# The first stage of an audio tower on one core: half the frequencies, normalisation on ScalarE, one tap's products on TensorE

## The chip, the core and the metric

One core of one Trainium2 chip runs the whole model of this kernel in one launch. The metric is device time in microseconds (us) of that core, the median of several runs. TensorE (PE) multiplies matrices, VectorE (DVE), ScalarE (ACT) and GpSimd (POOL) do elementwise work and reductions, and SyncE (SP) issues the DMA transfers. TensorE cannot be read from directly: its results stand in eight PSUM banks, and the other engines' data in SBUF.

## The reference, cut to what matters

The input x has 16 rows of 256 time steps and 192 channels. The change lies in the first of five parts, and in the seam to the second:

```python
h = depthwise_conv(x over time, 7 taps, SAME) + b_dw      # 192 channels
h = einsum('od,bds->bos', w_pw, h) + b_pw                  # 192 x 192
h = max_pool(relu(h), 2 over time)                         # 256 -> 128 steps
y = real(fft2(h))                                          # over 128 steps and 192 channels
h = (y - mean(y)) * rsqrt(var(y) + 1e-5) * gamma + beta    # over channels
h = h + attention(layernorm(h))                            # second part, row by row
...                                                        # three more parts, not touched
```

## The kernel before, in words

The first stage works on eight pairs of rows, pair u being rows u and u + 8. Channels lie on partitions: 128 channels of both rows in one tile (`x0`, 512 columns for two rows of 256 steps), the remaining 64 channels of both rows together in another (`x1`, 256 columns, the first row on partitions 0 to 63 and the second on 64 to 127). A pair goes through these steps:

- ScalarE makes the first tap with its bias (`a_tap`, tiles `cv`), and the product of the seventh tap (`a_last_product`, tiles `lt`).
- VectorE adds taps two to six, a chain of ten multiply-adds (`a_taps`, line L1343): 512 and 256 columns in turn.
- GpSimd adds the seventh product to both tiles (`a_last_tap`, L2089 and L2091); for pair 0 VectorE does.
- TensorE multiplies by `w_pw` (`a_pointwise`, tile `wpw`, eight products of 256 columns, into PSUM banks 0 to 3).
- VectorE pools (`a_pool`, four reductions), and ScalarE adds the bias and takes ReLU (`a_relu`, four instructions).
- TensorE makes the transform over the channels, real and imaginary parts of all 192 frequencies side by side (`a_dft_c`, tile `fd`, four products of 384 columns, banks 4 and 5). ScalarE copies the result to SBUF (`a_copy`, tiles `Z`), and TensorE multiplies by the cosine and sine matrices over time (`a_dft_t`, tile `fs`, four products of 192 columns, banks 6 and 7).
- VectorE takes mean and variance (`a_stats`). GpSimd makes 1/sqrt(var + eps) of each row by an addition and a power (`a_rstd`, L2037 and L2041). VectorE normalises out of PSUM (`a_norm`, L1413), and GpSimd multiplies by gamma and adds beta into `H` (`a_affine`, L2070 and L2073).

Each product in fp32 appears in the trace as two records, and line L580 is the helper through which most products go. No scheduler is at work: `pipelined(engine, n, unroll, ahead, stages)` writes out, for one engine, the list of stages for step t, each with a lag, and a stage with lag k does pair t - k. So the order on each engine is the order of its list, and engines meet only by semaphores: `after(engine, name, u, back, per, k)` waits until the step `name` has been done for pair u - back.

```python
pipelined(pe, B // 2, 2, 2, [(a_dft_c, 3), (a_pointwise, 2), (fold, 2), (a_dft_t, 3)])
pipelined(act, B // 2, 2, 2, [(a_copy, 3), (a_relu, 2), (fold_made, 2), (a_tap_, 0), (fold_read, 0),
                              (a_last_product, 0)])
pipelined(dve, B // 2, 2, 2, [(a_stats, 4), (b_first, 4), (a_taps, 1), (a_norm, 4), (a_pool, 2), (a_mark, 2)])
pipelined(pool, B // 2, 2, 2, [(a_rstd, 4), (a_last_tap, 1), (a_mark, 1), (a_affine, 4), (b_first, 4)])
```

Ahead of the first pair SP's queue loads, in this order, the columns, x of the first pairs, `wpw`, the identity, the attention's query and key weights (which TensorE turns and multiplies with one another, "folding": tile `held_w`, semaphore `in_fold`), the rest of x, `fd`, `fs` and the gamma and beta rows. TensorE turns the folding weights before its first pointwise.

The second stage goes row by row, from row 0 on: VectorE takes a row's statistics from `H`, GpSimd makes 1/sqrt (tiles `rsB`), VectorE normalises (`znB`), TensorE turns the row (lines L652 and L653), ScalarE copies the turned row out (`b_zT`, L1099), then come the products with `wqk`, the scores, softmax and values. Between them GpSimd makes a piece of a weight for a later part in every turn (`w_low`, L2051) and, in turn 2, packs the query and key weights of the third part (`pack_heads`, L2110). Rows 6 and 14, and 7 and 15, come from pairs 6 and 7.

## Time and profile before

| | |
|---|---|
| median of 3 runs | 712.59 us (712.52 to 712.72) |
| the profiled execution | 712.9 us, span 711.0 us, mean granted TensorE clock 0.965 |
| TensorE busy | 636.9 us (90% of the span) |
| VectorE busy | 482.3 us (68%) |
| ScalarE busy | 379.3 us (53%) |
| GpSimd busy | 239.7 us (34%) |

The span is what the trace shows from the first to the last instruction, and 1.9 us of the execution lie around it. The shares are means over five parts of very different kinds. The first stage takes up the first 87 us or so, and the seam to the second the 20 us after that. So the shares of the whole span say little about either, and both have to be read in their own windows.

### The profile page before, as it was taken

How to read it: one execution, taken by the hardware profiler on the slowest of the kernel's cores; microseconds unless marked ns; L12 is line 12 of the kernel's file. 1: busy time of each engine (PE TensorE's matmuls, PEld its weight loads, DVE VectorE, ACT ScalarE, POOL GpSimd, SP SyncE). 2: the span in 40 equal slices, each digit the busy share in tenths (PEclk: the TensorE clock that was granted, in tenths of full speed). 3: DMA queues.
4: the chain of work that ended last, by engine and by line, in shares of the span. 5: the costliest groups of instructions: out<-in, count | busy, mean ns of one | idle time of the engine just before them, and what ended most of it. 6: DMA issues, size and time to landing. Idle time of an engine off the chain costs nothing. (4 is left out here: it accounts for less than half of the span.)

```text
span 711.0 us, 13421 instructions
## 1 busy us (share of the span) xinstructions
PE 636.9 (90%) x4221; PEld 546.2 (77%) x4230; DVE 482.3 (68%) x1261; ACT 379.3 (53%) x1025; POOL 239.7 (34%) x443
## 2 busy tenths in 40 slices
PE   3988869978999988999999999999999999999635
PEld 2666669967787776888999998898789888997422
DVE  7899557757767762233375153766878789968896
ACT  3544234457788785333352235526672657385644
POOL 0388755656887775145400010001100100101111
PEclk9999989989999999999999999999999999999865
DMA  6800022200100100300000000000000000000000
GB/s 215 333 1 0 8 49 44 47 8 16 24 15 14 21 8 17 110 1 1 1 1 1 1 0 1 1 1 0 1 0 1 24 1 1 2 1 24 1 23 22
DMA packets 30607, 18.49 MB, mean 26 GB/s; under 512 B 23834, under 2 KB 28632, under 8 KB 30168
## 3 DMA queue, kind: packets, MB, share of 16 engines
q1 hardware_dynamic: 30552, 17.80, 8.7%
q8 instruction: 29, 0.48, 0.3%
q14 instruction: 26, 0.21, 0.1%
HBM read 16.22 MB, written 1.57 MB: 25 GB/s over the span
## 5 line engine op out<-in xcount | busy, mean ns | idle before, releaser
L580 PE MATMUL PS<-WD,G 128*128 128x192 f32 x960 | 165.2, 327 | 0.0
L580 PE MATMUL PS<-X,WU 128*128 128x512 f32 (+1 forms) x720 | 153.4, 365 | 3.5 <-ACT G L1163 1.4
L580 PEld LDWEIGHTS PS<-WD,G 128*128 128x128 f32 x960 | 155.6, 190 | 0.9
L1163 ACT ACTIVATE G<-PS,cols 128x512 f32<-128x512 f32 (+1 forms) x144 | 88.3, 617 | 113.5 <-PE PS L580 111.9
L580 PEld LDWEIGHTS PS<-X,WU 128*128 128x128 f32 x720 | 120.0, 188 | 28.1 <-ACT G L1163 4.2
L1133 ACT ACTIVATE E<-PS,nmC 128x128 f32<-128x128 f32 x192 | 67.5, 400 | 4.3 <-DVE nmC L1562 4.3
L2142 POOL TENSOR_TENSOR E<-E,rdC 128x512 f32<-128x512 f32 x48 | 49.1, 1041 | 24.2 <-DVE rdC L1575 21.6
L2227 POOL TENSOR_SCALAR rsF<-rsF 128x1 f32<-128x1 f32 x16 | 4.0, 247 | 145.6 <-ACT q2F L1288 145.6
L1343 DVE SCALAR_TENSOR_TENSOR cv<-x,cols,cv 128x512 f32<-128x512 f32 x80 | 44.4, 628 | 8.7 <-ACT cv L1039 8.6
L1133 ACT ACTIVATION_READ_ACCUMULATOR E<-PS,nmC 128x1 f32 x192 | 46.0, 240 | 0.0
L1343 DVE SCALAR_TENSOR_TENSOR H<-PS,comb,H 128x192 f32<-128x192 f32 x64 | 23.7, 410 | 31.9 <-PE PS L580 31.5
L2037 POOL TENSOR_SCALAR rs_group<-mv_group 128x4 f32<-128x4 f32 (+1 forms) x9 | 2.1, 232 | 115.6 <-DVE mv_group L1766 77.2
L764 PE MATMUL PS<-ident,E 128*128 128x128 f32 x192 | 31.0, 287 | 7.7 <-POOL E L2142 7.4
L1346 DVE TENSOR_TENSOR X<-PS,X 128x192 f32<-128x192 f32 (+3 forms) x40 | 15.7, 418 | 30.0 <-ACT X L1168 24.6
L764 PEld LDWEIGHTS PS<-ident,E 128*128 128x128 f32 x192 | 22.0, 146 | 14.0 <-POOL E L2142 7.3
L2217 POOL TENSOR_SCALAR gsF<-mvF 128x4 f32<-128x4 f32 (+1 forms) x5 | 1.0, 197 | 91.3 <-DVE mvF L1885 91.3
L580 PE MATMUL PS<-cv,wpw 128*128 128x256 f32 x128 | 30.0, 389 | 0.0
L580 PEld LDWEIGHTS PS<-cv,wpw 128*128 128x128 f32 x128 | 25.1, 197 | 5.1
L2051 POOL TENSOR_TENSOR WU<-raw,WU 128x240 f32 (+1 forms) x32 | 22.3, 697 | 11.5 <-ACT WU L1031 11.4
L580 PE MATMUL PS<-zTC,wqkC 128*128 128x128 f32 x192 | 25.4, 284 | 0.6 <-DVE kTC L1346 0.6
L1063 ACT ACTIVATE hT<-hp,cols 128x128 f32<-128x128 f32 x16 | 6.5, 403 | 34.3 <-DVE hp L1394 34.3
L580 PE MATMUL PS<-kTC,qTC 32*128 32x128 f32 x384 | 21.6, 293 | 3.4 <-ACT E L1133 3.4
(266 smaller groups left out, 1369.5 us busy)
## 6 DMA issues: line engine op xcount, KB each, us to landing
raw<-in_w_ffn SPq DMA_DIRECT2D x32, 120.0 KB, 2.6
WD<-in_w_ffn SPq DMA_DIRECT2D x1, 2880.0 KB, 16.4
x<-in_x0b SPq DMA_DIRECT2D x1, 1572.0 KB, 6.6
rows<-in_rows SPq DMA_DIRECT2D x1, 1314.0 KB, 11.2
out<-H SPq DMA_DIRECT2D x3, 384.0 KB, 2.6
MIX<-in_w_in SPq DMA_DIRECT2D x1, 1024.0 KB, 5.1
x<-in_x1b SPq DMA_DIRECT2D x1, 786.0 KB, 8.0
x<-in_x0a SPq DMA_DIRECT2D x1, 524.0 KB, 3.5
```

What stands on the lines that cost most here:

```text
L580: return nc.tensor.matmul(o, l, r, start=start, stop=stop, **kw)
L764: last = pe.transpose(PS[:, 4 + r % 2, j * T:(j + 1) * T], c["E"][u.slot][:, 4 * r + j, :], ident[:, :])
L1063: act.activation(a["hT"][i][:, 0, :], a["hp"][i][:, 0, :], ACT.Relu, bias=col("b_pw", 0))
L1133: last = act.activation(c["E"][i][:, k, :], PS[:, j, g * T:(g + 1) * T], ACT.Exp, bias=c["nm"][i][:, k:k + 1], scale=-1.0, accum_out=c["su ...
L1163: act.activation(q["G"][:, m, 0:size * T], up_bank(m)[:, 0:size * T], ACT.Gelu, bias=cols[:, HB + w * HCH + m:HB + w * HCH + m + 1]).then_ ...
L1343: return dve.scalar_tensor_tensor(out=o, in0=i0, scalar=sc, in1=i1, op0=op0, op1=op1, **kw)
L1346: return dve.tensor_tensor(o, i0, i1, op)
L2037: pool.tensor_scalar(tmp, src, eps, None, ALU.add).then_inc(s[sem + "_a"], 1)
L2051: pool.tensor_tensor(WU[:, :, 1, bass.ts(u.v, PIECE)], raw[u.slot][:, :, :], WU[:, :, 0, bass.ts(u.v, PIECE)].bitcast(F32), ALU.subtract). ...
L2142: pool.tensor_tensor(e, e, c["rd"][u.slot][:, 4 * r:4 * r + 4].rearrange("p (h one) -> p h one", one=1) .to_broadcast([128, 4, T]), ALU.mu ...
L2217: pool.tensor_scalar(S[0], var, 1.0 + EPS_RMS, EPS * EPS_RMS, ALU.mult, ALU.add).then_inc(s["f_rs_a"], 1)
L2227: pool.tensor_scalar(rs[:, 7:8], rs[:, 0:1], 1.0 / BH, EPS_RMS, ALU.mult, ALU.add).then_inc(s["f_ms"], 1)
```

## The change

The input h of the transform is real, so the 192 frequencies over the channels hold only 97 different ones: the others are their conjugates. `fd` now has real and imaginary parts of 97 frequencies, and a product over the channels has 194 columns instead of 384. Over time, the lower 96 columns of y come as before from cosine and sine. The upper 96 read the same `Z` from column 96 down to column 1, with the sine negated (ScalarE makes the negated matrix once). Both rows of a pair share one PSUM bank for y, and there are two such banks in turn.

The normalisation moves from VectorE to ScalarE (`a_norm`, one activation with scale and bias for each row). For that, GpSimd makes for both rows of a pair at once var + eps, minus the mean, the power, and their product, four small instructions in place of four.

The pointwise product is regrouped: output channels 0 to 127 of both rows lie in one bank (`full`), the remaining 64 of both rows together in another (`rest`). One product has 512 columns and eight have 256. The seventh tap of the last 64 channels is no longer made on ScalarE and added on GpSimd: TensorE multiplies the input `x1`, moved by six steps, by weights that hold the tap's factor (`wt` and a part of `wpw`, made once by GpSimd). For these channels VectorE adds taps two to five, ScalarE and GpSimd do the sixth, so VectorE's chain has nine multiply-adds. Pooling is one reduction of 512 columns and one of 256, and ReLU is two instructions.

The order changes in three places. On ScalarE the first tap of the next pair stands ahead of the ReLUs. The products over the channels wait for both ReLUs at once. And 1/sqrt, normalisation, gamma and beta of pairs 6 and 7 leave the first stage and are done in turns 1 to 4 of the second, with the packing of the head weights moved from turn 2 to turn 5. On SP's queue `wpw` comes in six loads instead of three, and `fd` in three instead of one.

The diff, cut to its core:

```diff
+            for r, k, at, c0, c1 in ((slice(0, 128), 0, 0, 0, 128), (slice(0, 64), 1, 0, 0, 128), (slice(64, 128), 2, 0, 0, 128),
+                                     (slice(0, 128), 0, 192, 128, C), (slice(0, 64), 1, 192, 128, C),
+                                     (slice(64, 128), 1, 256, 128, C)):
+                sp.dma_start(A["wpw"][r, k, at:at + c1 - c0], d["wpw"][r, k and 1, c0:c1]).then_inc(s["in_pw"], 16)
...
+            half_spectrum = d["fd"].rearrange("p k (h c) -> p k h c", h=2)[:, :, :, 0:C // 2 + 1]
+            for r, k in ((slice(0, 128), 0), (slice(0, 64), 1), (slice(64, 128), 2)):
+                sp.dma_start(A["fd"][r, k, :, :], half_spectrum[r, k and 1, :, :]).then_inc(s["in_dft"], 16)
+            sp.dma_start(A["fs"][:, 0:2, :], d["fs"]).then_inc(s["in_dft"], 16)
...
             def a_pointwise(u):
+                cv0, cv1, w = a["cv0"][u.slot], a["cv1"][u.slot], a["wpw"]
+                full, rest = PS[:, 2 * u.slot, :], PS[:, 2 * u.slot + 1, 0:S]
+                last_tap = a["x1"][:, u.v, TAPS - 1:TAPS - 1 + S]
+                if u.lo == 0:
+                    pe.wait_ge(s["w_tap"], 2)
                 after(pe, "last_tap", u, per=2)
+                after(pe, "pooled", u, back=2, per=2, k=1)
+                mm(full, w[:, 0, 0:128], cv0[:, :, :], True, False)
                 for p in range(2):
-                    bank = PS[:, 2 * u.slot + p, :]
-                    after(pe, "pooled", u, back=2, per=2, k=p + 1)
-                    for m in range(2):
-                        o, k = bank[:, m * S:m * S + S], slice(m * 128, m * 128 + 128)
-                        mm(o, a["wpw"][:, 0, k], a["cv0"][u.slot][:, p, :], True, False)
-                        last = mm(o, a["wpw"][:, 1 + p, k], a["cv1"][u.slot][:, :], False, True)
-                    last.then_inc(s["pointwise"], 1)
+                    o = full[:, p * S:(p + 1) * S]
+                    mm(o, wt[:, p, :], last_tap, False, False)
+                    last = mm(o, w[:, 1 + p, 0:128], cv1[:, :], False, p == 1)
+                last.then_inc(s["pointwise"], 1)
+                after(pe, "pooled", u, back=2, per=2, k=2)
+                mm(rest, w[:, 0, 192:320], cv0[:, 0, :], True, False)
+                mm(rest, w[:, 0, 128:256], cv0[:, 1, :], False, False)
+                mm(rest, w[:, 2, 192:320], last_tap, False, False)
+                mm(rest, w[:, 1, 192:320], cv1[:, :], False, True).then_inc(s["pointwise"], 1)
...
+                h0, h1 = a["hT"][2 * u.slot], a["hT"][2 * u.slot + 1]
+                after(pe, "relu", u, per=2)
                 for p in range(2):
-                    h = a["hT"][2 * u.slot + p]
-                    after(pe, "relu", u, per=2, k=p + 1)
+                    o = PS[:, 4 + p, 0:C + 2]
                     after(pe, "z_copied", u, back=1, per=2, k=p + 1)
-                    mm(PS[:, 4 + p, 0:2 * C], h[:, 0, :], a["fd"][:, 0, :], True, False)
-                    mm(PS[:, 4 + p, 0:2 * C], h[:, 1, :], a["fd"][:, 1, :], False, True)\
-                        .then_inc(s["dft_c"], 1)
+                    mm(o, h0[:, p, :], a["fd"][:, 0, :, :], True, False)
+                    mm(o, h1[:, 0, :], a["fd"][:, 1 + p, :, :], False, True).then_inc(s["dft_c"], 1)
...
+                    pe.wait_ge(s["fold_read"], 6)
+                y = PS[:, 6 + u.slot, 0:2 * C].rearrange("p (s c) -> p s c", s=2)
+                low, high = y[:, :, 0:C // 2], y[:, :, C // 2:C]
+                cos, sin, minus_sin = (a["fs"][:, k, :] for k in range(3))
+                up, down = slice(0, C // 2), slice(C // 2, 0, -1)
+                after(pe, "z_copied", u, per=2)
+                after(pe, "y_normed", u, back=2, per=2)
+                mm(low, cos, a["Z"][:, :, 0, up], True, False)
+                mm(low, sin, a["Z"][:, :, 1, up], False, True)
+                mm(high, cos, a["Z"][:, :, 0, down], True, False)
+                mm(high, minus_sin, a["Z"][:, :, 1, down], False, True).then_inc(s["dft_t"], 1)
...
+                k = TAPS - 2
                 act.activation(a["lt1"][:, :], a["x1"][:, u.v, k:k + S], ACT.Copy,
                                scale=cols[:, TAP + TAPS + k:TAP + TAPS + k + 1]).then_inc(s["last_product"], 1)
...
+                i = 2 * u.slot
+                after(act, "dft_c", u, back=2, per=2)
+                after(act, "pooled", u, per=2, k=1)
+                act.activation(a["hT"][i][:, :, :], a["hp"][i][:, :, :], ACT.Relu, bias=col("b_pw", 0)).then_inc(s["relu"], 1)
+                after(act, "pooled", u, per=2, k=2)
+                act.activation(a["hT"][i + 1][:, 0, :], a["hp"][i + 1][:, 0, :], ACT.Relu, bias=col("b_pw", 1))\
+                    .then_inc(s["relu"], 1)
...
+            def a_norm(u):
+                for p in range(2):
+                    i, rs = 2 * u.slot + p, a["rs"][u.slot]
+                    after(act, "a_nb", u)
+                    after(act, "h_A", u, back=2, per=2, k=p + 1)
+                    act.activation(a["yn"][i][:, :], PS[:, 6 + u.slot, p * C:(p + 1) * C], ACT.Identity,
+                                   bias=rs[:, 3, p:p + 1], scale=rs[:, 1, p:p + 1]).then_inc(s["y_normed"], 1)
...
-            pipelined(act, B // 2, 2, 2, [(a_copy, 3), (a_relu, 2), (fold_made, 2), (a_tap_, 0), (fold_read, 0),
-                                          (a_last_product, 0)])
-            phase_end(act, "act", 1)
+                    act.copy(Bm["wqk"][:, :, :], PS[:, 6, :].rearrange("p (k c) -> p k c", k=2)).then_inc(s["fold_read"], 1)
+                    act.wait_ge(s["in_dft"], 16 * 4)
+                    act.mul(a["fs"][:, 2, :], a["fs"][:, 1, :], -1.0).then_inc(s["fold_read"], 1)
+
+            pipelined(act, B // 2, 2, 2, [(a_copy, 3), (a_mark, 3), (a_tap_, 0), (a_relu, 2), (fold_made, 2), (not_last(a_norm), 4),
+                                          (fold_read, 0), (a_last_product, 0)])
...
+                                     (only(2, lambda: a_norm(sixth)), 0), (only(3, lambda: a_norm(seventh)), 0)], behind=2)
...
+                    if k == TAPS - 2:
+                        break
...
+                for k, width in ((0, 2 * S), (1, S)):
+                    after(dve, "pointwise", u, per=2, k=k + 1)
+                    after(dve, "relu", u, back=2, per=2, k=k + 1)
+                    dve.tensor_reduce(a["hp"][i + k][:, 0:2 - k, :].rearrange("p s t -> p (s t)"),
+                                      PS[:, i + k, 0:width].rearrange("p (t two) -> p t two", two=2), AX.X, ALU.max)\
+                        .then_inc(s["pooled"], 1)
...
-            pipelined(dve, B // 2, 2, 2, [(a_stats, 4), (b_first, 4), (a_taps, 1), (a_norm, 4), (a_pool, 2), (a_mark, 2)])
+            pipelined(dve, B // 2, 2, 2, [(a_stats, 4), (b_first, 4), (a_taps, 1), (a_pool, 2), (a_mark, 2)])
...
+            pool.tensor_scalar(wt[:, :, :], a["wpw"][:, 1:3, 0:128], cols[:, k:k + 1], None, ALU.mult).then_inc(s["w_tap"], 1)
+            pool.tensor_scalar(a["wpw"][:, 2, 192:320], a["wpw"][:, 1, 192:320], cols[:, k:k + 1], None, ALU.mult)\
+                .then_inc(s["w_tap"], 1)
...
+                rs = a["rs"][u.slot]
+                mean, var = (a["mv"][u.slot][:, :, k] for k in range(2))
+                after(pool, "y_normed", u, back=2, per=2)
+                after(pool, "a_mv", u, per=2, nop=True)
+                pool.tensor_scalar(rs[:, 0, :], var, EPS, None, ALU.add).then_inc(s["a_rs_a"], 1)
+                pool.tensor_scalar(rs[:, 2, :], mean, -1.0, None, ALU.mult).then_inc(s["a_minus"], 1)
+                after(pool, "a_rs_a", u)
+                pool.tensor_tensor(rs[:, 1, :], rs[:, 0, :], expo[:, 0:1].to_broadcast([128, 2]), ALU.pow)\
+                    .then_inc(s["a_rstd"], 1)
+                after(pool, "a_minus", u)
+                after(pool, "a_rstd", u, nop=True)
+                pool.tensor_tensor(rs[:, 3, :], rs[:, 2, :], rs[:, 1, :], ALU.mult).then_inc(s["a_nb"], 1)
...
-            pipelined(pool, B // 2, 2, 2, [(a_rstd, 4), (a_last_tap, 1), (a_mark, 1), (a_affine, 4), (b_first, 4)])
+            pipelined(pool, B // 2, 2, 2, [(not_last(a_rstd), 4), (a_last_tap, 1), (a_mark, 1), (not_last(a_affine), 4), (b_first, 4)])
...
-            pipelined(pool, B, 2, 2, [(from_second(b_rstd), 0), (only(2, pack_heads), 0), (only(B - 2, lambda: c_rstd(first)), 0),
+            pipelined(pool, B, 2, 6, [(from_second(b_rstd), 0), (only(1, lambda: a_rstd(sixth)), 0),
+                                      (only(2, lambda: a_affine(sixth)), 0), (only(3, lambda: a_rstd(seventh)), 0),
+                                      (only(4, lambda: a_affine(seventh)), 0), (only(5, pack_heads), 0), (only(B - 2, lambda: c_rstd(first)), 0),
```

On ScalarE, for one pair in the middle of the stage, stood these rows before (`cv00` and `cv10` take the first tap, `lt` the last product, `hT` the ReLUs):

```order
L1071 COPY Z0<-PS 128x384 [waits dft_t,dft_c]
L1071 COPY Z1<-PS 128x384 [waits dft_t,dft_c]
L1063 ACTIVATE hT0<-hp0,cols 128x128 [waits dft_c,pooled]
L1064 ACTIVATE hT0<-hp0,cols 64x128
L1063 ACTIVATE hT1<-hp1,cols 128x128 [waits dft_c,pooled]
L1064 ACTIVATE hT1<-hp1,cols 64x128
L1039 ACTIVATE cv00<-x0,cols 128x512 [waits pointwise]
L1041 ACTIVATE cv10<-x1,cols 128x256
L1048 ACTIVATE lt0<-x0,cols 128x512 [waits last_tap]
L1050 ACTIVATE lt1<-x1,cols 128x256
```

And these rows stand there now:

```order
L1094 COPY Z<-PS 128x194 [waits dft_c,dft_t]
L1094 COPY Z<-PS 128x194 [waits dft_c]
L1061 ACTIVATE cv00<-x0,cols 128x512 [waits pointwise]
L1063 ACTIVATE cv10<-x1,cols 128x256
L1085 ACTIVATE hT0<-hp0,cols 128x256 [waits pooled,dft_c]
L1087 ACTIVATE hT1<-hp1,cols 128x128 [waits pooled]
L1102 ACTIVATE yn0<-PS,rsA0 128x192 [waits h_A,a_nb]
L1102 ACTIVATE yn1<-PS,rsA0 128x192 [waits h_A,a_nb]
L1070 ACTIVATE lt0<-x0,cols 128x512 [waits last_tap]
L1073 ACTIVATE lt1<-x1,cols 128x256
```

The two taps have moved ahead of the ReLUs and wait for the pointwise product alone, four ReLUs have become two, and the two normalisations stand between them and the last product.

On GpSimd, at the end of the first stage and the start of the second, stood these rows before (`rsA`, `yn` and `H` belong to pairs of the first stage, `rsB1` to row 1 of the second, `WU` is the weight piece):

```order
L2037 TENSOR_SCALAR rsA2<-mvA2 128x1 [waits a_mv]
L2041 TENSOR_TENSOR rsA2<-rsA2,expo 128x1 [waits a_rs_a]
L2037 TENSOR_SCALAR rsA3<-mvA3 128x1 [waits a_mv]
L2041 TENSOR_TENSOR rsA3<-rsA3,expo 128x1 [waits a_rs_a]
L2070 TENSOR_TENSOR yn2<-yn2,rows 128x192 [waits y_normed]
L2073 TENSOR_TENSOR H<-yn2,rows 128x192 [waits a_gamma]
L2070 TENSOR_TENSOR yn3<-yn3,rows 128x192 [waits y_normed]
L2073 TENSOR_TENSOR H<-yn3,rows 128x192 [waits a_gamma]
L2037 TENSOR_SCALAR rsB1<-mvB1 128x1 [waits phase_pool,b_mv,phase_dve,phase_pe,phase_act]
L2041 TENSOR_TENSOR rsB1<-rsB1,expo 128x1 [waits b_rs_a]
L2051 TENSOR_TENSOR WU<-raw0,WU 128x5x48 [waits w_hi]
```

Now the queue has these rows from row 1's 1/sqrt on, and the same again two turns later for pair 7:

```order
L2070 TENSOR_SCALAR rsB1<-mvB1 128x1 [waits phase_pool,b_mv,phase_dve,phase_pe,phase_act]
L2074 TENSOR_TENSOR rsB1<-rsB1,expo 128x1 [waits b_rs_a]
L2101 TENSOR_SCALAR rsA0<-mvA0 128x2 [waits y_normed,a_mv]
L2102 TENSOR_SCALAR rsA0<-mvA0 128x2
L2104 TENSOR_TENSOR rsA0<-rsA0,expo 128x2 [waits a_rs_a]
L2108 TENSOR_TENSOR rsA0<-rsA0 128x2 [waits a_minus,a_rstd]
L2084 TENSOR_TENSOR WU<-raw0,WU 128x5x48 [waits w_hi]
L2070 TENSOR_SCALAR rsB0<-mvB0 128x1 [waits b_mv]
L2074 TENSOR_TENSOR rsB0<-rsB0,expo 128x1 [waits b_rs_a]
L2117 TENSOR_TENSOR yn0<-yn0,rows 128x192 [waits y_normed]
L2120 TENSOR_TENSOR H<-yn0,rows 128x192 [waits a_gamma]
L2084 TENSOR_TENSOR WU<-raw1,WU 128x5x48 [waits w_hi]
```

Row 1's 1/sqrt no longer stands behind pairs 6 and 7; their work has moved in behind the 1/sqrt of rows 1 to 4.

## Rows read from the trace of the kernel before

**Rows 1.** Windows: length, each engine's busy time (count), granted clock, DMA share, GB/s.

```profile
30.12:66.91 36.79, 31.35 (x129) 23.00 (x128) 34.52 (x82) 17.25 (x41) 27.75 (x38) 1.00 0.07 28
...
90.80:97.60 6.80, 4.51 (x19) 4.42 (x20) 2.02 (x6) 1.49 (x5) 4.54 (x10) 0.50 0.19 42
```

**Rows 2.** VectorE's timeline: start, length, work, idle before and its releaser.

```profile
30.12 5.38 DVE L1343 SCALAR_TENSOR_TENSOR cv<-x,cols,cv 128x512 f32<-128x512 f32 x10 [0.23 <-ACT cv L1039]
...
48.34 5.72 DVE L1343 SCALAR_TENSOR_TENSOR cv<-x,cols,cv 128x512 f32<-128x512 f32 x10 [0.65 <-ACT cv L1039]
53.98 0.85 DVE L1413 TENSOR_SCALAR yn<-PS,mvA,rsA 128x192 f32<-128x192 f32 x2
54.76 0.41 DVE L1392 TENSOR_REDUCE hp<-PS 128x128 f32<-128x256 f32 x1
...
56.08 0.62 DVE L1402 BATCH_NORM_STATS2 stA<-PS 128x6 f32<-128x192 f32 x2
...
57.63 5.71 DVE L1343 SCALAR_TENSOR_TENSOR cv<-x,cols,cv 128x512 f32<-128x512 f32 x10 [0.65 <-ACT cv L1039]
```

**Rows 3.** ScalarE's timeline from the ReLUs to the last product.

```profile
55.53 0.40 ACT L1063 ACTIVATE hT<-hp,cols 128x128 f32<-128x128 f32 x1 [4.98 <-DVE hp L1394]
...
56.79 0.80 ACT L1039 ACTIVATE cv<-x,cols 128x512 f32<-128x512 f32 x1
57.50 0.59 ACT L1041 ACTIVATE cv<-x,cols 128x256 f32<-128x256 f32 x1
57.99 0.71 ACT L1048 ACTIVATE lt<-x,cols 128x512 f32<-128x512 f32 x1
```

**Rows 4.** TensorE's timeline, the three pieces of one step.

```profile
46.99 2.85 PE L580 MATMUL PS<-fd,hT 128*128 128x384 f32 x8
49.67 3.62 PE L580 MATMUL PS<-cv,wpw 128*128 128x256 f32 x16
54.60 1.54 PE L580 MATMUL PS<-Z,fs 128*128 128x192 f32 x8 [1.31 <-DVE yn L1413]
```

**Rows 5.** GpSimd's timeline.

```profile
48.43 1.11 POOL L2073 TENSOR_TENSOR H<-yn,rows 128x192 f32<-128x192 f32 x1
...
49.99 0.93 POOL L2041 TENSOR_TENSOR rsA<-rsA,expo 128x1 f32<-128x1 f32 x1
...
53.81 1.38 POOL L2089 TENSOR_TENSOR cv<-cv,lt 128x512 f32<-128x512 f32 x1 [1.45 <-DVE cv L1343]
...
55.83 0.59 POOL L2070 TENSOR_TENSOR yn<-yn,rows 128x192 f32<-128x192 f32 x1
```

**Rows 6.** The seam: timelines of ScalarE, GpSimd and TensorE.

```profile
86.85 0.37 ACT L1099 COPY zTB<-PS 128x256 f32<-128x256 f32 x1 [1.30 <-PEq L479]
...
107.52 0.37 ACT L1099 COPY zTB<-PS 128x256 f32<-128x256 f32 x1 [0.47 <-PE PS L653]
...
88.95 0.59 POOL L2070 TENSOR_TENSOR yn<-yn,rows 128x192 f32<-128x192 f32 x1
...
91.39 0.22 POOL L2037 TENSOR_SCALAR rsB<-mvB 128x1 f32<-128x1 f32 x1
...
92.23 0.69 POOL L2051 TENSOR_TENSOR WU<-raw,WU 128x240 fp32r<-128x240 f32 x1
...
93.09 0.48 PE L652 MATMUL PS<-ident,znB 128*128 128x128 f32 x1 [4.59 <-DVE znB L1430]
```

**Rows 7.** Timelines of SP and TensorE, and a DMA issue (last: landing time).

```profile
10.23 0.59 SPq L487 DMA_DIRECT2D x<-in_x0b  x1
10.87 0.42 SPq L487 DMA_DIRECT2D x<-in_x1b  x1
...
11.72 1.97 PE L615 MATMUL PS<-ident,held_w 128*128 128x128 f32 x8 [11.72 <-DMA held_w<-in_cols]
...
x<-in_x1b SPq DMA_DIRECT2D x1, 786.0 KB, 8.0
```

**Rows 8.** A group by shape from a later stage (last: busy, mean ns).

```profile
L2041 POOL TENSOR_TENSOR rs_group<-rs_group,expo 128x2 f32<-128x2 f32 x2 | 1.5, 728 | 0.2
```

117 lines of the change are left out of this document (45 added, 72 removed).

## The prediction

> **What bounds the kernel now.** I read the windows by stage first, then one round of the first stage engine by engine, then the seam between the first and second stage. From 30.12 to 66.91 us, which is four rounds (one round is one pair of batch rows), VectorE is busy 34.52 of 36.79 us, TensorE 31.35, GpSimd 27.75, ScalarE 17.25, all at full clock [rows 1]. The stage is VectorE's. One of its rounds goes from 48.34 to 57.63: a chain of ten multiply-adds, two normalisations, four max-pools at 0.33 from start to start, statistics, and 0.65 of waiting for ScalarE's first tap [rows 2]. That wait has a plain cause: ScalarE makes the next pair's first tap behind its four ReLUs, and the ReLUs sit 4.98 until VectorE has pooled [rows 3]. TensorE has three pieces per pair: the products over channels, 2.68 from 46.99 to 49.67 (0.17 less than their 2.85, which counts the end of the last), the pointwise ones, 3.62 and so 3.45 less that end, or 0.43 for one of eight, and those over time, 1.54 and so 1.37 (1.34 by the rate of the first, which have twice the columns), with 1.31 of waiting for VectorE's normalisation of the PSUM bank [rows 4]. GpSimd waits 1.45 for the chain, so it works 7.84 of 9.29 [rows 5]. No engine of the four has much room: that decides what the change can be worth.
>
> At the seam TensorE waits 4.59 for the normalised row 1, since GpSimd first finishes 1/sqrt, gamma and beta of pairs 6 and 7, and turns to row 1 at 91.39 [rows 6]. TensorE's granted clock is 0.50, that is 1.2 GHz, from 90.80 to 97.60, against 1.00 (2.4 GHz) in the rounds [rows 1]: it fell in this wait. From the copy of row 0's turn (86.85) to that of row 5 (107.52) there are 20.67 us [rows 6].
>
> **The opening.** Six loads replace three for `wpw`, all ahead of the identity, the folding weights and the rest of x on SP's queue. An issue takes up to 0.64 there, from 10.23 to 10.87 [rows 7], so three more make 1.8 to 1.9. The last part of x landed 8.0 after its issue at 10.87 [rows 7], at 18.9; now at about 20.7. TensorE's first work (11.72 [rows 7]) is 1.8 later too, but the taps of pairs 0 and 1 hide that. What is late next: ScalarE's tap of pair 2 now stands ahead of ReLU 0 and waits for x. From 20.7: tap 1.20 (0.71 + 0.49), ReLUs 0.75 (the four of 128 columns take 0.31 each from 55.53 to 56.79, 512 columns take 0.71; so 0.44 estimated for 256, and 0.31) [rows 3], products over the channels 1.3, pointwise 4.3, products over time 1.3 (both worked out below), statistics 0.9, five hand-offs of 0.1: the chain of pair 3 starts at about 31.0 instead of 30.12. I take **+1.0**. Below: +0.3 if the loads land where they did (bandwidth, not issue, sets them); above: +2, if the 388-byte pieces of `fd` land a microsecond after ReLU 0. Memsets, the two products for `wt` on GpSimd (1.38 bounds each, the add of 512 columns [rows 5]) and the negated sine on ScalarE (0.31 for 128 columns [rows 3]) cost nothing while the folding weights, for which TensorE waits until 11.72, and x are still to land; without that cover they are 3 together.
>
> **A round.** VectorE: the chain at 30.12, ahead of the first gamma/beta instruction, is 5.38 [rows 2], or 1.08 for a pair of pieces; of five 256-wide ones one goes, between a third (its share of the columns) and half of that, taken 0.43: 4.95. Two normalisations go (0.78, 53.98 to 54.76). Four pools (1.32, to 56.08) become one of 512 and one of 256 columns; 0.33 for the small one, between 0.33 and 0.66 for the large, taken 0.60: 0.93. Statistics stay at 0.90. That is 6.8. But GpSimd and VectorE get in each other's way: the add that starts at 48.43 beside a chain takes 1.11, its like at 55.83 beside pools 0.59, and the chain that had the first beside it takes 5.72, and the one without 5.38 [rows 2, 5]. So far one of the four gamma/beta instructions meets a chain. With only 1.9 us per round outside it, and GpSimd's last tap (2.0) filling those, all four will: 4 x 0.34 = 1.36, and the round is 8.15. With 0.1 of hand-off: **8.25**.
>
> The Trainium skill, page "SBUF — State Buffer", section "Who interferes with whom", speaks against this part of the change: a VectorE instruction with two SBUF inputs and a GpSimd instruction that reads SBUF contend for a shared port, and whoever comes second is blocked for the whole instruction of the other. By that rule each of the four could cost the chain its full 0.59, and a round would be 9.15; the trace shows 0.34 for the one meeting it has.
>
> The other loops of a round: ScalarE and TensorE, from the end of a pointwise to the next: tap 1.20, ReLUs 0.75, products over channels 1.3 (half of the 2.68, as 194 columns stand for 384), pointwise 10 units of 256 columns at 0.43 instead of 8 = 4.3, three hand-offs: 7.85. The products over time (four of 192 columns as before, 1.3) lie under tap and ReLUs. These 7.85 are the lower bound of the round. GpSimd: 7.84, plus 3 x 0.52 for the three newly met adds, minus one power of 0.93, plus a small instruction of about 0.7: 9.2, the upper bound. ScalarE has 17.25 of 36.79 in use; the two normalisations (about 0.49 each, as a tap of 256 columns [rows 3]) are hidden as long as the round is above 5. I stay with VectorE's 8.25, since the 0.34 is measured in this very loop. Four rounds to the chain of pair 7: 33.0 instead of 36.79, **-3.8** (-5.4 at 7.85, 0 at 9.2).
>
> **The tail** from that chain to row 0's turn, 19.94 now (66.91 to 86.85 [rows 1, 6]): chain and pools 7.2, ReLUs and two hand-offs 0.9, TensorE 1.3 + 4.3 + 1.3 + 1.3, copies of Z and hand-offs 0.9, last product 1.3, turn and copy 0.7: 19.2, taken 19.3, **-0.6** (-1.5 to 0).
>
> **The seam.** 1/sqrt and gamma/beta of pairs 6 and 7 leave GpSimd's queue ahead of row 1 and come back in turns 1 to 4 of the second stage, the packing of heads moves to turn 5. So the 4.59 goes, and GpSimd becomes what is late: in its queue behind each deferred step stand the next rows' 1/sqrt, for which VectorE, then TensorE wait. From row 0's copy: 1.3, an estimate, until row 1's statistics are there; turns 1 and 3 each 0.84 (row's 1/sqrt, 91.39 to 92.23), 1.65 (the four small instructions, three at 0.31 and the power 0.73), 0.69 (weight piece) = 3.2 [rows 6, 8]; turns 2 and 4 0.84, 2.44 (four adds and products, 88.95 to 91.39 [rows 6]), 0.69 = 4.0; in turn 2 another 1.1, because the adds wait for ScalarE's normalisation at the end of its turn; then row 5's 0.84 and 0.7 to its copy. 1.3 + 3.2 + 5.1 + 3.2 + 4.0 + 1.5 = 18.3; packing in turn 5 stands behind row 5's 1/sqrt but ahead of its weight piece, taken 0.5: 18.8 instead of 20.67, **-1.8**. It holds at full clock: the longest pause of TensorE in this chain is some 2 us, against 4.59. If the clock falls all the same, I put it at 1.0: of TensorE's 4.51 of work in the window at half clock [rows 1] about half would be saved at full, and about half of that lies on the path. Below: -3.2, if the wait of 1.1 and the packing hide. Above: +2.5, see rivals.
>
> **Sum:** +1.0 - 3.8 - 0.6 - 1.8 = -5.2 against the profiled execution, 712.9 (span 711.0 and 1.9 around it). The median of the runs is 712.59, 0.3 lower; so 707.4. Nothing after row 5 changes, and no transfer there was issued early enough to hold it.
>
> **Rivals.**
> *The port sets the round* (12%). If all adds cost GpSimd 0.52, its 9.2 is the round. For it: GpSimd's 7.84. Against: an add right behind a delayed one starts when the chain has just been let through, and the small instructions are no more than before. Rounds 0, opening +1.0, tail 0, seam -1.8: 711.8. The rule of the Trainium skill's page named above would bring this about.
>
> *The seam takes it back* (9%). If each of turns 1 to 4 waits once more across engines, as turn 2 does, 3 x 1.1, and the clock falls (1.0): seam +2.5 instead of -1.8: 711.7.
>
> *Backward streams are slow* (7%, the slower side). The upper 96 channels read Z from column 96 down to 1. No row here shows a product that reads backward; I price it like a forward one. TensorE has 0.4 per round to spare (7.85 against 8.25). The two backward products are 0.65 per pair; at four times that they add 1.95 to the loop, if tap and ReLUs don't cover them: rounds of 9.8, +2.4 in four; the tail has two pairs of them (+3.9 - 0.6), the opening one (+2.0 + 1.0); seam -1.8: 719.5. It ends even, 5.2 given back, from a factor of about two and a half; at two it costs some 3 and the change is still faster.
>
> **Chances and range.** The forecast 72%, by itself 704.8 to 710.1 (rounds at 7.85 and a seam of -2.8 give -7.8, rounds at 8.6 with an opening of +1.5 and the seam at -1.0 give -2.5); with the seam at -3.2 its low end is 704.4. A difference under 0.2%, 1.4 us, is what a measurement here can't tell from no change. Half of the first two rivals lies in that band, half below it. Faster 0.82, same 0.11, slower 0.07. The range goes from that low end to the first two rivals, **704.4 to 711.9**, and leaves out the third.
>
> **What would show it.** After: rounds between starts of VectorE's chains of 7.8 to 8.6 and no wait for the first tap; adds of gamma and beta often near 1 us and chains of about 6.3 for nine pieces; pair 3's chain at 30.5 to 31.5; TensorE's four products over time 1.3 per pair (more than 1.5: backward costs); row 0's turn at 82 to 84; no 4.6 wait, but several of 1 to 2 behind GpSimd, granted clock 1.00 there. Wrong it would be above all by the port, whose price rests on a single meeting per round.

## The result and the profile after

The changed kernel takes 708.8 us (median of 5 runs, 708.27 to 709.77) against 712.59 for the kernel before on the same chip (5 runs, 711.99 to 713.31): a ratio of 0.9953, 95% interval 0.9942 to 0.9964. It is 3.8 us faster where 5.2 were forecast. The profiled execution is the highest of the five (709.77, span 707.8, mean granted clock 0.965). The same kernel ran once more among the experiments (`c_after`: 707.88, ratio 0.9941, 0.9927 to 0.9955, profiled at 707.33 with a span of 705.5). So there are two traces of it, and stages that differ between them show what no edit did.

Between the marks that the prediction used (VectorE's chain of pair 3, that of pair 7, ScalarE's copies of the turned rows 0 and 5, the span's end), in us:

| stage | before | forecast | after | same kernel again |
|---|---|---|---|---|
| opening, to pair 3's chain | 30.12 | +1.0 | 32.20 (+2.08) | 31.22 (+1.10) |
| four rounds | 36.79 | -3.8 | 32.91 (-3.88) | 32.92 (-3.87) |
| tail, to row 0's copy | 19.94 | -0.6 | 19.54 (-0.40) | 19.55 (-0.39) |
| seam, to row 5's copy | 20.67 | -1.8 | 20.91 (+0.24) | 20.09 (-0.58) |
| all that follows, unchanged code | 603.5 | 0 | 602.2 (-1.2) | 601.7 (-1.8) |
| sum | 711.0 | -5.2 | -3.2 | -5.5 |

The four rounds together came out as forecast, to 0.1. The seam didn't. The opening is late, by a different amount in each execution.

The windows of the changed kernel answer to [rows 1]: the four rounds, then the seam, and a microsecond of the opening (busy time of PE, PEld, DVE, ACT and POOL, granted clock, DMA share, GB/s).

```profile
32.20:65.11 32.91, 29.28 (x140) 24.50 (x141) 31.59 (x63) 17.05 (x40) 27.35 (x37) 1.00 0.07 28
...
84.30:105.00 20.70, 14.87 (x90) 13.28 (x88) 10.64 (x48) 8.18 (x27) 14.53 (x32) 0.84 0.24 49
...
16.00:17.00 1.00, 1.00 (x3) 0.45 (x2) 1.00 (x4) 1.00 (x4) 0.00 (x0) 1.00 1.01 415
```

VectorE works 31.59 of 32.91, still the fullest engine. Its timeline, against [rows 2], shows the first chain, before gamma and beta set in, the wait at the end of the first round, and a whole steady round:

```profile
32.20 4.95 DVE L1383 SCALAR_TENSOR_TENSOR cv<-x,cols,cv 128x512 f32<-128x512 f32 x9
...
39.35 0.63 DVE L1442 BATCH_NORM_STATS2 stA<-PS 128x6 f32<-128x192 f32 x2 [0.95 <-PE PS L589]
...
48.15 6.55 DVE L1383 SCALAR_TENSOR_TENSOR cv<-x,cols,cv 128x512 f32<-128x512 f32 x9
54.62 1.01 DVE L1434 TENSOR_REDUCE hp<-PS 128x256 f32<-128x512 f32 x2
55.56 0.61 DVE L1442 BATCH_NORM_STATS2 stA<-PS 128x6 f32<-128x192 f32 x2
56.09 0.35 DVE L1447 BATCH_NORM_AGGREGATE mvA<-stA 128x2 f32<-128x6 f32 x2
56.36 6.57 DVE L1383 SCALAR_TENSOR_TENSOR cv<-x,cols,cv 128x512 f32<-128x512 f32 x9
```

No row of the steady round has a wait: the 0.65 for the first tap is gone. This round is 8.21, from start to start 6.47 for the chain, 0.94 for the pools, 0.80 for the statistics. The four rounds differ: 7.98, 7.97, 8.21 and 8.75. In the first, VectorE waits for TensorE, and the last holds 0.53 of row 0's statistics for the second stage. GpSimd in the steady round, against [rows 5]:

```profile
47.85 0.72 POOL L2138 TENSOR_TENSOR cv<-cv,lt 128x256 f32<-128x256 f32 x1
48.53 1.03 POOL L2117 TENSOR_TENSOR yn<-yn,rows 128x192 f32<-128x192 f32 x1
49.65 0.66 POOL L2120 TENSOR_TENSOR H<-yn,rows 128x192 f32<-128x192 f32 x1
...
53.02 1.19 POOL L2104 TENSOR_TENSOR rsA<-rsA,expo 128x2 f32<-128x2 f32 x1
54.35 0.41 POOL L2108 TENSOR_TENSOR rsA<-rsA 128x2 f32<-128x2 f32 x1
54.84 1.26 POOL L2136 TENSOR_TENSOR cv<-cv,lt 128x512 f32<-128x512 f32 x1
```

It doesn't wait either: the last tap starts 0.08 after the small instructions, where it waited 1.45 before. Products and adds alternate between 1.03 and 0.66, so of four only two are near 1 us. TensorE's timeline, against [rows 4, 7] and, from 84 us on, the wait of [rows 6]:

```profile
13.42 1.97 PE L633 MATMUL PS<-ident,held_w 128*128 128x128 f32 x8 [13.42 <-DMA held_w<-in_cols]
...
16.89 1.06 PE L589 MATMUL PS<-x,wt 128*128 128x256 f32 x2
17.74 1.06 PE L589 MATMUL PS<-cv,wpw 128*128 128x256 f32 x2
...
20.79 0.59 PE L589 MATMUL PS<-x,wpw 128*128 128x256 f32 x2
21.22 0.59 PE L589 MATMUL PS<-cv,wpw 128*128 128x256 f32 x2
21.65 2.48 PE L589 MATMUL PS<-held_w 128*128 128x256 f32 x8
...
53.76 1.47 PE L589 MATMUL PS<-Z,fs 128*128 128x192 f32 x8
...
87.57 0.33 PE L674 MATMUL PS<-ident,znB 128*128 128x128 f32 x1 [1.27 <-DVE znB L1463]
87.73 0.35 PE L675 MATMUL PS<-ident,znB 128*128 128x128 f32 x1
89.18 1.22 PE L589 MATMUL PS<-zTB,qTB 128*128 128x128 f32 x4 [1.10 <-ACT qTB L1144]
```

The four products over time, two of them reading backward, take 1.47, against 1.54 before. In the opening a product of 256 columns takes 0.85 from start to start at 16.89 and 0.43 from 20.79 on. ScalarE shows what that costs, and then the seam:

```profile
21.92 0.81 ACT L1061 ACTIVATE cv<-x,cols 128x512 f32<-128x512 f32 x1 [4.30 <-PE PS L589]
...
84.65 0.37 ACT L1138 COPY zTB<-PS 128x256 f32<-128x256 f32 x1 [2.86 <-PEq L486]
88.47 0.39 ACT L1053 CAST WU<-raw 128x240 fp32r<-128x240 f32 x1 [3.44 <-DMA raw<-in_w_ffn]
88.76 0.36 ACT L1144 COPY qTB<-PS 128x256 f32<-128x256 f32 x1
89.03 0.38 ACT L1138 COPY zTB<-PS 128x256 f32<-128x256 f32 x1
...
98.54 0.91 ACT L1102 ACTIVATE yn<-PS,rsA 128x192 f32<-128x192 f32 x2 [0.71 <-POOL rsA L2108]
...
105.56 0.37 ACT L1138 COPY zTB<-PS 128x256 f32<-128x256 f32 x1 [0.63 <-PE PS L675]
```

Pair 2's tap is released by TensorE's first pointwise at 21.92, not by x. At the seam a cast of the first raw weight piece (`raw`) holds ScalarE 3.44; row 0's q copy and row 1's copy stand behind it, though TensorE had turned row 1 by 88.08. The piece's transfer was issued only at the end of the first stage. SyncE's timeline has that issue, and the six loads of `wpw`; they take 3.45, so TensorE starts at 13.42 instead of 11.72:

```profile
2.11 3.45 SPq L501 DMA_DIRECT2D wpw<-in_wpw  x6
...
84.61 1.25 SPq L557 DMA_DIRECT2D raw<-in_w_ffn  x2
```

### The profile page after: what moved, and what is told of

Same layout as the page of the kernel before. It is cut to its first block and busy times, and to the rows that moved or that the text cites. A ratio compares the mean times of both kernels' runs of the same rounds, so it can differ in the third digit from the quotient of the medians.

```text
span 707.8 us, 13390 instructions
## 1 busy us (share of the span) xinstructions
PE 634.8 (90%) x4246; PEld 548.9 (78%) x4246; DVE 473.7 (67%) x1222; ACT 378.7 (53%) x1026; POOL 241.2 (34%) x445
## 5 line engine op out<-in xcount | busy, mean ns | idle before, releaser
L1383 DVE SCALAR_TENSOR_TENSOR cv<-x,cols,cv 128x512 f32<-128x512 f32 (+1 forms) x72 | 45.8, 706 | 4.8 <-ACT cv L1061 4.8
L589 PE MATMUL PS<-cv,wpw 128*128 128x256 f32 (+1 forms) x96 | 30.7, 430 | 0.0
L2084 POOL TENSOR_TENSOR WU<-raw,WU 128x240 fp32r<-128x240 f32 (+1 forms) x32 | 22.4, 700 | 7.4 <-ACT WU L1053 7.3
L589 PEld LDWEIGHTS PS<-zTC,wqkC 128*128 128x128 f32 x192 | 24.0, 201 | 0.8 <-ACT zTC L1160 0.8
L1595 DVE TENSOR_REDUCE nmC<-PS 128x8 f32<-128x1024 f32 x16 | 19.6, 1225 | 6.5 <-PE PS L589 6.2
```

Source lines behind the costliest of these rows:

```text
L589: return nc.tensor.matmul(o, l, r, start=start, stop=stop, **kw)
L1383: return dve.scalar_tensor_tensor(out=o, in0=i0, scalar=sc, in1=i1, op0=op0, op1=op1, **kw)
L1595: dve.tensor_reduce(c["nm"][u.slot][:, 0:8].rearrange("p (j g) -> p j g", j=2), PS[:, 0:2, :].rearrange("p j (g t) -> p j g t", g=4), AX.X ...
L2084: pool.tensor_tensor(WU[:, :, 1, bass.ts(u.v, PIECE)], raw[u.slot][:, :, :], WU[:, :, 0, bass.ts(u.v, PIECE)].bitcast(F32), ALU.subtract). ...
```

## Theories

**A (rounds).** VectorE's chain, slowed by GpSimd on the way to SBUF, sets the round. Rival: GpSimd sets it, or the TensorE-ScalarE loop. **B (opening).** The three extra issues make it late. Rival: x does, or TensorE's slow first products. **C (seam).** The late raw piece holds ScalarE, and the clock falls behind it. Rival: GpSimd's queue with the deferred work. **D (parts).** Which of the edits pay: deferral, order of taps, the seventh tap on TensorE, the normalisation on ScalarE. Half the frequencies and the regrouped pointwise, pools and ReLUs weren't taken back by themselves in any run.

The kernels ran in three groups, each beside the kernel before on its chip: 712.79 (first four), 712.60 (next four), 712.12 (last four). Ratios are to that.

## Experiments on the opening and the seam

The numbers are those of the order in which the kernels ran; the diffs are against the changed kernel.

**1. The three loads for the channels above 128 behind the folding weights** (`in_pw2` is a semaphore of their own, on which GpSimd and the first product of `rest` wait):

```diff
-                                     (slice(0, 128), 0, 192, 128, C), (slice(0, 64), 1, 192, 128, C),
-                                     (slice(64, 128), 1, 256, 128, C)):
...
+            for r, k, at, c0, c1 in ((slice(0, 128), 0, 192, 128, C), (slice(0, 64), 1, 192, 128, C),
+                                     (slice(64, 128), 1, 256, 128, C)):
+                sp.dma_start(A["wpw"][r, k, at:at + c1 - c0], d["wpw"][r, k and 1, c0:c1]).then_inc(s["in_pw2"], 16)
             load(A["x0"][:, 2:8], "x0b", "in_x")
```

> The changed kernel with three of the six loads of wpw (those of the last 64 output channels) moved behind the folding weights on SP's queue, so that only three stand ahead of them as before the change. If the three extra issues are what makes the opening late (TensorE's first work at 13.42 instead of 11.72, pair 3's chain at 32.20 instead of 30.12), TensorE starts at 11.7, the first pointwise ends about 2 us earlier, then the rest of x, which still lands near 20.9, is what is late: pair 3's chain at 31.0 to 31.4, time about 708.8 - 1.0 = 707.8. If something else holds the opening (the two more units of the pointwise at the low clock, fd, ScalarE's order), the chain stays at 32.0 to 32.2 and the time at 708.8.

709.49 (6 runs), ratio 0.9956 (0.9939 to 0.9972): nothing gained, for a reason that neither theory named. TensorE did start at 11.70 and was through pointwise 0 before x landed. ScalarE and TensorE then:

```profile
20.79 0.81 ACT L1066 ACTIVATE cv<-x,cols 128x512 f32<-128x512 f32 x1 [4.89 <-DMA x<-in_x1b]
```

```profile
22.93 1.50 PE L591 MATMUL PS<-fd,hT 128*128 128x194 f32 x5 [1.13 <-ACT hT L1092]
```

The tap now waits for x, and TensorE for the ReLU behind it. After that pause the clock is at its lower level, as the window shows, and pair 3's chain starts at 32.73.

```profile
24.00:26.00 2.00, 2.00 (x6) 1.54 (x5) 2.00 (x5) 1.01 (x4) 0.00 (x0) 0.50 1.00 301
```

So a TensorE that starts earlier is not enough: x stands next, as the prediction had it. In this kernel x is still behind all six loads, and no run loads it earlier.

**2. The first two raw pieces loaded ahead of the stage's end.**

```diff
+            for i in range(2):
+                sp.dma_start(raw[i][:, :, :], w_ffn[:, :, bass.ts(i, PIECE)]).then_inc(s[f"in_w{i}"], 16)
             ended(1)
             def load_piece(u):
+                if isinstance(u.v, int) and u.v < 2:
+                    return
```

> The changed kernel with the first two weight pieces of the second stage (raw) loaded during the first stage, instead of at its end. If their landing (issued 84.61, landed 88.44) is what makes ScalarE copy row 1's turn late (89.03, while TensorE had turned it at 88.1), row 1's copy comes at about 88.1, TensorE's pause of 1.10 goes, its clock stays up or falls for a shorter time, and row 5's copy comes at 103.0 to 104.6 instead of 105.56: time 706.8 to 707.9. If GpSimd's queue with the deferred work sets the seam, row 5's copy stays within 0.5 of 105.56 and the time within 0.5 of 708.8.

708.78 (ratio 0.9949, 0.9935 to 0.9963): nothing gained. Row 1's copy comes 3.39 after row 0's instead of 4.38, row 2's 3.12 after that instead of 4.82, and the clock is at 0.97 over the 14 us up to 96. But row 3's still comes 5.71 after row 2's (5.50 in the changed kernel), row 4's 4.24 after that instead of 2.48, and the seam is 20.42. ScalarE's timeline shows what row 3 waits for:

```profile
94.75 0.92 ACT L1107 ACTIVATE yn<-PS,rsA 128x192 f32<-128x192 f32 x2 [1.11 <-POOL rsA L2113]
95.55 0.37 ACT L1143 COPY zTB<-PS 128x256 f32<-128x256 f32 x1
```

The normalisation of pair 7 stands ahead of row 3's copy and waits for GpSimd. Then the clock falls there:

```profile
96.00:102.00 6.00, 6.00 (x25) 5.91 (x26) 2.52 (x10) 1.31 (x5) 4.74 (x10) 0.50 0.23 41
```

So 2.7 were gained by row 2 and 2.2 lost again up to row 5, 1.8 of them in row 4, at the lower clock. The raw piece was the first thing late, GpSimd's queue the next, and the clock falls without a late piece too.

**3. No deferral**: pairs 6 and 7 end in the first stage and the packing stays in turn 2.

```diff
-  (not_last(a_norm), 4)            +  (a_norm, 4)
-  (not_last(a_rstd), 4)            +  (a_rstd, 4)
-  (not_last(a_affine), 4)          +  (a_affine, 4)
-  (only(1, ...a_rstd(sixth)), 0) ... (only(4, ...a_affine(seventh)), 0), (only(5, pack_heads), 0)
+  (only(2, pack_heads), 0)
```

> The changed kernel with the deferral undone: 1/sqrt, normalisation, gamma and beta of pairs 6 and 7 stand in the first stage's lists again, and the packing of heads in turn 2. If the deferral is worth something although the seam came out as long as before (20.91 against 20.67), GpSimd does 8.2 us of it ahead of row 1, whose copy comes at 93 to 94 instead of 89.03, and row 5's at 107 to 108 instead of 105.56: time 710.3 to 711.2. If the deferral only moves the same work to another place, row 5's copy stays within 0.5 of 105.56 and the time within 0.6 of 708.8.

712.14 (12 runs), ratio 0.9995 (0.9986 to 1.0004). Against the change (0.9953 and 0.9941) the deferral is worth some 3.0 to 3.8, about the whole gain of the change and more than was expected. It doesn't come from the seam as I cut it, which is shorter here (18.48), but from the tail, 25.54 instead of 19.54. ScalarE's rows show the place:

```profile
89.05 0.91 ACT L1102 ACTIVATE yn<-PS,rsA 128x192 f32<-128x192 f32 x2 [3.78 <-POOL rsA L2107]
89.85 0.37 ACT L1138 COPY zTB<-PS 128x256 f32<-128x256 f32 x1
```

With the normalisation on ScalarE, the last pairs' stand ahead of row 0's copy, which moves from 84.65 to 89.85. So the deferral was needed to make up for a cost of the other edit.

**6. GpSimd's deferred work in smaller portions**, with the early pieces: 1/sqrt of the two pairs in turns 1 and 2, one row of gamma and beta in each of turns 3 to 6, packing and the head biases in turn 7.

```diff
+  (only(2, lambda: a_rstd(seventh)), 0), (only(3, lambda: a_affine(sixth, (0,))), 0),
+  (only(4, lambda: a_affine(sixth, (1,))), 0), (only(5, lambda: a_affine(seventh, (0,))), 0),
+  (only(6, lambda: a_affine(seventh, (1,))), 0), (only(7, pack_heads), 0),
-  (only(6, head_biases), 0)        +  (only(7, head_biases), 0)
```

> The changed kernel with the first two weight pieces loaded early, as in the run before, and the deferred work of pairs 6 and 7 spread: both 1/sqrt in turns 1 and 2, gamma and beta of one row in each of turns 3 to 6, packing in turn 7. If the seam is held by GpSimd's long turns (3.1 and 4.0 of work ahead of the next row's 1/sqrt, with waits for ScalarE in between) and by the clock that falls in TensorE's waits, row 0's to row 5's copy takes 16.5 to 18.5 instead of 20.91 at a clock near 1.00, and the time is 2 to 4 below the changed kernel. If the amount of the work and not its place sets the seam, it stays at 20 to 21 or the loss comes back in turns 5 to 8: within 1 of the changed kernel.

708.45 (0.9947, 0.9933 to 0.9960). The seam is 18.25, 1.8 to 2.7 below the change, though at a clock of 0.81 and not near 1.00 as expected. The median gains nothing that can be told: what follows row 5 takes 604.3, 2.1 to 2.6 longer. ScalarE loses it in turn 9, where a raw piece is late behind the six bias loads on SP's queue.

```profile
114.55 0.39 ACT L1058 CAST WU<-raw 128x240 f32 x1 [2.48 <-DMA raw<-in_w_ffn]
```

**10. The same with the packing in turn 0**, the head biases left in turn 6.

```diff
-  (only(7, pack_heads), 0)         +  (only(0, pack_heads), 0)
-  (only(7, head_biases), 0)        +  (only(6, head_biases), 0)
```

> The spread deferral with the early weight pieces, and the packing of heads in turn 0 instead of 7, with its biases issued in turn 6 as in the changed kernel. The run with packing in turn 7 had the seam at 18.25 (row 0's to row 5's copy) but waited 2.48 for a weight piece in turn 9, behind the six issues of the biases. If that queue on SP took the gain back, the seam stays at 18 to 18.7, the wait of turn 9 is gone, and the time is 2 to 4 below the changed kernel, about 705 to 706.8. If the gain of the seam is given back elsewhere, the time stays within 1 of 708.8.

705.03 (0.9897, 0.9882 to 0.9913), against 707.88 for the changed kernel beside it. Seam 18.12, and the wait of 2.48 is 0.38. So with the raw piece and GpSimd's queue both mended, and no transfer made late, the seam gives some 2 us. The early pieces alone gave nothing (experiment 2); the smaller portions alone weren't run, so the worth of each stays open. The second half of C fails: in experiments 6 and 10 no raw piece is late in the seam, and the clock falls there all the same, at 85.4, while TensorE waits for row 1.

## Experiments on the rounds

**4. The seventh tap of the last 64 channels back** on ScalarE and GpSimd, with ten multiply-adds on VectorE.

```diff
-                    if k == TAPS - 2:
-                        break
-                    mm(o, wt[:, p, :], last_tap, False, False)
-                mm(rest, w[:, 2, 192:320], last_tap, False, False)
```

> The changed kernel with the seventh tap of the last 64 channels back on ScalarE and GpSimd, and the sixth in VectorE's chain: ten pieces in the chain, and three products of 256 columns less for TensorE per pair (seven units in place of ten). If VectorE and GpSimd set the round (8.22), it becomes 8.6 to 8.7, four rounds cost +1.7, while the opening (one to two pointwise) and the tail (two) are 1.3 shorter for each pointwise: pair 3's chain at 30.5 to 31.2, row 0's copy 2 us nearer to pair 7's chain, in sum 706.5 to 708. If the loop of TensorE and ScalarE sets the round, rounds become 7 to 7.6 and the time 702 to 705.

705.98 (0.9906, 0.9889 to 0.9923): **faster** than with it. The rounds are 32.67 against 32.91: the first is 0.96 shorter, since VectorE doesn't wait for TensorE there, the other three together 0.72 longer. The tail is 18.56 against 19.54. VectorE's chain of ten:

```profile
55.02 6.70 DVE L1380 SCALAR_TENSOR_TENSOR cv<-x,cols,cv 128x512 f32<-128x512 f32 x10
```

One more multiply-add made the chain longer by only 0.15, where it is 0.40 without gamma and beta beside it (5.35 against 4.95). In the tail, with one pair in flight, the three products lie bare. The tail and the rounds make 1.2 of the 2.5 to 3.3 by which the ratios differ. In two more pairs of kernels below the opening was 1.3 to 1.4 shorter too. Here it is 31.24, with the clock at 0.50 from 24 to 26 us, as in experiment 1.

**5. ReLU ahead of the next tap**, as before the change.

```diff
-  (a_copy, 3), (a_mark, 3), (a_tap_, 0), (a_relu, 2), (fold_made, 2)
+  (a_copy, 3), (a_mark, 3), (a_relu, 2), (fold_made, 2), (a_tap_, 0)
```

> The changed kernel with one thing undone: on ScalarE the ReLUs stand ahead of the next pair's first tap again. If VectorE's chain and what GpSimd does beside it set the round (8.22), VectorE waits about 0.65 for its first tap in each round as before the change: steady rounds of 8.7 to 8.9, +2 in four, against up to 1 gained in the opening, where ReLU 0 no longer waits for x: 1 to 2 above the changed kernel. If the loop of TensorE and ScalarE sets the round, the products over the channels come 1.2 earlier and rounds are 8.2 or shorter: the same time as the changed kernel or less.

709.14 (0.9954, 0.9936 to 0.9971), no change that can be told. The wait is back:

```profile
56.62 6.33 DVE L1383 SCALAR_TENSOR_TENSOR cv<-x,cols,cv 128x512 f32<-128x512 f32 x9 [0.49 <-ACT cv L1061]
```

Yet steady rounds are 8.53 to 8.57, only some 0.34 longer than 8.21, and the chain is 0.22 shorter. That fits GpSimd meeting less of the chain: it waits 1.02 for ScalarE's normalisation, and its last small instruction comes after the chain's end. The first round is shorter by 0.5, so the four add up to 33.13.

**7. Experiments 4 and 6 together.**

> The run before with the seventh tap of the last 64 channels back on ScalarE and GpSimd. The seventh tap alone gave 2.7 less than the changed kernel, in the opening and the tail, and the spread works in the seam, so they add: 4.7 to 6.5 below the changed kernel, about 702.3 to 704.1 on the scale of its 708.8. If the gain of the first came from its seam, they don't add: 3 below.

704.89 (0.9889, 0.9863 to 0.9914), against 0.9947 for 6 alone: faster again without the products, by some 4, in a wide interval and a little less than expected. It isn't the same gain in the same places. The tail is 20.22 here, since TensorE pauses for 2.84 in it and the clock is at 0.50 from 72 to 75, so that a pointwise takes 4.71 instead of 3.18. With fewer products TensorE has longer pauses. Between 30 and 80 us the clock falls twice in each of the three kernels with the tap back (experiments 4, 7 and 11), each time behind a pause of 2.45 or more, and in no other kernel here.

**8. Beta left out**: GpSimd writes yn times gamma into `H`, two adds less per pair.

```diff
-                    pool.tensor_tensor(a["yn"][i][:, :], a["yn"][i][:, :], row("gamma"), ALU.mult)
-                    pool.tensor_tensor(h, a["yn"][i][:, :], row("beta"), ALU.add).then_inc(s["h_A"], 1)
+                    pool.tensor_tensor(h, a["yn"][i][:, :], row("gamma"), ALU.mult).then_inc(s["a_gamma"], 1)
```

> The changed kernel with the addition of beta left out: GpSimd's multiplication by gamma writes the row itself, so two of its four 192-column instructions per pair are gone. If VectorE and GpSimd hold each other up and set the round, VectorE's chain falls from 6.55 to about 5.9 and the steady round from 8.22 to the 7.98 of the first one, where TensorE waits for ScalarE alone. If TensorE and ScalarE already set it, the chain gets shorter but the rounds stay at 8.2. Beside this the tail loses some 1.2 (beta of pair 5 stands ahead of row 0's 1/sqrt) and the seam up to 2.

703.82 (0.9881, 0.9864 to 0.9898). Against the changed kernel most of that comes from the tail (17.85) and the seam (17.62). Chains fall to 5.63, but the round only to 7.99: VectorE waits 0.60 for TensorE ahead of its statistics, and TensorE for ReLU.

```profile
55.01 0.63 DVE L1442 BATCH_NORM_STATS2 stA<-PS 128x6 f32<-128x192 f32 x2 [0.60 <-PE PS L589]
55.56 0.36 DVE L1447 BATCH_NORM_AGGREGATE mvA<-stA 128x2 f32<-128x6 f32 x2
55.83 5.63 DVE L1383 SCALAR_TENSOR_TENSOR cv<-x,cols,cv 128x512 f32<-128x512 f32 x9
```

```profile
55.69 1.58 PE L589 MATMUL PS<-fd,hT 128*128 128x194 f32 x8 [0.78 <-ACT hT L1087]
```

So A holds, in that GpSimd's adds lengthen the chain (4.95 beside no gamma or beta instruction, 5.63 beside two, 6.55 beside four: 0.34 each for the first two, 0.46 for the others). The TensorE-ScalarE loop lies 0.2 beneath, at 7.99, where 7.85 had been worked out, and it is this loop that sets the changed kernel's first round (7.98).

**12. Normalisation back on VectorE**, and with it no deferral.

```diff
+            dve.tensor_scalar(a["yn"][i][:, :], PS[:, 6 + u.slot, p * C:(p + 1) * C], ..., ALU.subtract, ALU.mult)
-  (a_stats, 4), (b_first, 4), (a_taps, 1), (a_pool, 2)
+  (a_stats, 4), (b_first, 4), (a_taps, 1), (d_norm, 4), (a_pool, 2)
```

> The changed kernel with the normalisation back on VectorE (out of PSUM, as before the change) and without the deferral; GpSimd still makes its four small instructions. If VectorE with GpSimd beside it sets the round, it becomes 8.22 + 0.78 = 9.0, four rounds 35.5 to 36.5 instead of 32.91, nearly the 36.79 of before: then it is the move of the normalisation that gave the rounds their gain, and neither half the frequencies nor the regrouped pooling. If the loop of TensorE and ScalarE sets it, the round stays at 8.0 to 8.3. The seam has its long wait of TensorE again: time 712 to 715 in the first case, 709.5 to 712 in the second.

710.25 (11 runs), ratio 0.9975 (0.9964 to 0.9986). The rounds didn't go to 9.0: they are 7.98, 8.18, 8.44 and 8.96, 33.56 in all, so 0.78 of work on VectorE costs 0.2 on average. VectorE's chain and GpSimd's rows ahead of it and beside it, in one of them:

```profile
56.23 6.00 DVE L1382 SCALAR_TENSOR_TENSOR cv<-x,cols,cv 128x512 f32<-128x512 f32 x9
```

```profile
53.95 1.27 POOL L2143 TENSOR_TENSOR cv<-cv,lt 128x512 f32<-128x512 f32 x1 [0.75 <-DVE cv L1382]
...
55.86 0.59 POOL L2124 TENSOR_TENSOR yn<-yn,rows 128x192 f32<-128x192 f32 x1
```

VectorE is longer at work that reads PSUM, and GpSimd's first product of gamma falls into that: it takes 0.59 instead of 1.03, so three of the four meet the chain, which is 0.55 shorter in return. That refutes the plain form of A, by which VectorE's work adds up. Beside experiment 3 (0.9995), which has no deferral either, this kernel is the faster one: the move of the normalisation to ScalarE loses some 1.4 by itself (the two intervals touch), and gains only with the deferral, by 1.6 to 2.4 (0.9953 and 0.9941 against 0.9975). Row 1's long wait is back as well (8.67 between the first two rows' copies) and the seam takes 22.37.

For D in the rounds: taken back one at a time, the move of the normalisation is worth 0.65 of the 3.88, the order of the taps 0.22, the seventh tap -0.24. Most of the gain, some 3, is left for half the frequencies and the regrouped pointwise, pools and ReLUs. The pools' part can be read from the rows (0.94 instead of 1.32 in each round); no run separates the rest.

## Control and the best version

**9. The changed kernel again.**

> The changed kernel once more, unchanged, on the chip of the other experiments. If its first trace showed a late opening by chance (its products ran at 0.85 instead of 0.43 from start to start until about 19.4, in three of the experiments with the same opening only until 16.9 to 18), pair 3's chain starts at 30.8 to 31.4 here instead of 32.20. If the opening itself costs 2.1, the chain starts at 32.0 to 32.3. Time within 1 of 708.8 in either case, 0.9940 to 0.9965 of the kernel before.

707.88 (0.9941, 0.9927 to 0.9955). Its rounds and its tail repeat to 0.01. Its opening doesn't, as TensorE's rows show against those at 16.89 and 21.65 above:

```profile
16.89 0.61 PE L589 MATMUL PS<-x,wt 128*128 128x256 f32 x2
17.34 0.59 PE L589 MATMUL PS<-cv,wpw 128*128 128x256 f32 x2
...
20.36 2.48 PE L589 MATMUL PS<-held_w 128*128 128x256 f32 x8
```

In this execution the products run at their later rate from 16.89 on, in the other from 19.45. Pointwise 0 then ends at 20.36, ahead of x (20.9), and pair 3's chain starts at 31.22. So B's second rival makes the difference of 0.98 between the two. The 1.10 that is left fits the prediction's path: ScalarE's tap waits for x until 20.96 (forecast 20.7), and the chain starts 10.26 later (forecast 10.3).

**11. Experiment 10 with the seventh tap back**, the version to which the runs pointed.

> The run before with the seventh tap of the last 64 channels back on ScalarE and GpSimd. The two gains lie in different stages and should add: 5 to 7 below the changed kernel, 701.8 to 704, 0.985 to 0.988 of the kernel before. If the run before gains nothing, this is near 705 to 706.

702.19 (0.9858, 0.9843 to 0.9873): 9.9 below the kernel before, 5.7 below the change, the fastest complete version here. Its seam is 16.18 at full clock, where experiment 10 with the same seam code needed 18.12 at 0.81:

```profile
83.42:101.54 18.12, 15.23 (x91) 13.96 (x92) 10.88 (x48) 8.29 (x27) 13.87 (x32) 0.81 0.22 47
```

```profile
80.75:96.93 16.18, 13.04 (x91) 11.27 (x92) 10.74 (x48) 8.21 (x27) 13.99 (x32) 1.00 0.24 52
```

The first window is experiment 10's, the second this one's. The instructions are the same but for the clock and what was done ahead of them, so the fallen clock costs about 1.9 in this pair. Experiments 6 and 7, which share a seam's code too, point the same way: 18.25 at 0.81, 17.43 at 0.90.

## Why the prediction was right, and where it was wrong

- **Direction and size.** Faster was right. 3.8 of the 5.2 came; the time lies in the range. The total owes something to luck: opening and seam missed by 3.1 together (1.3 in the second execution), and 1.2 to 1.8 came from stretches for which nothing was forecast.
- **Rounds, -3.8: right** (-3.88, -3.87), with errors that cancel. The chain takes 6.47 from start to start where 4.95 and 4 x 0.34 make 6.31, since a meeting costs 0.40 on the mean; pools 0.94 (0.93); statistics 0.80 (0.90); the hand-off of 0.1 isn't there. Two rounds are shorter than the steady 8.21, and one is longer by row 0's statistics, which the sum left out. What the sum hid is that it isn't a sum: VectorE and GpSimd both work without a pause and share what is lost (experiments 8 and 12). The rival in which the port sets the round at 9.2 fell, for the reason given against it: of GpSimd's four, those behind a delayed one take 0.66. So did the rule of the Trainium skill, page "SBUF — State Buffer", section "Who interferes with whom", as I had priced it: a full block each time would have made 9.15, and the trace shows 8.2. The page's words on a block for the whole instruction stand with VectorE's two-port modes, and to price two SBUF inputs by them was my step. That the two engines contend, as the rule has it, the trace bears out (4.95 with no gamma or beta instruction beside the chain, 6.55 with four).
- **Backward reads: right**, they cost nothing (1.47 for four products, forward and backward, 1.54 before). That rival fell.
- **Opening, +1.0: right in one execution (+1.10), short in the other (+2.08).** In the execution with +1.10 the path was right too: x, then ScalarE's tap. The step that failed in the other is "the taps of pairs 0 and 1 hide that": TensorE's later start is hidden only if its first products speed up early. The Trainium skill, page "TensorE: Matmul & The Clock Gate", Part 1, says that how many of the first products run slowly differs from run to run; the two traces agree (until 16.89 in one execution, until 19.45 in the other).
- **Tail, -0.6:** -0.4. The three products of the seventh tap lie bare there; without them it is 18.56 (experiments 4 and 11, at full clock from 68 us on).
- **Seam, -1.8: wrong** (+0.24, -0.58), and this is most of what was missing. Two steps failed. "No transfer there was issued early enough to hold it" was said of what comes after row 5, and the seam itself I didn't look over for transfers: the raw piece, issued at the stage's end, landed at 88.4 and held row 1. "It holds at full clock", since no pause of TensorE exceeded some 2 us: none did, and the clock fell at 87.8, behind a pause of 1.27 for row 1 and before the 1.10 behind the raw piece; its mean over the seam was 0.84 (0.92 in the other execution, where it fell at 88.6). I had put the clock at 1.0; the pair of experiments 10 and 11 says 1.9. Of the waits behind one another, GpSimd's for ScalarE's normalisation of pair 6, put at 1.1, took 2.42, and 0.31 with the early pieces (experiment 2); ScalarE's for GpSimd, for pair 7, was 0.71. With raw piece and portions mended and the clock at 1.00 (experiment 11) the seam was 16.18.
- **After row 5, 0:** -1.2 and -1.8 in unchanged code. Some 0.6 to 0.7 of it lies between row 5's copy and the third part's first turned row (32.03 before, 31.36 and 31.43); I didn't find the cause, and no run was made for it. The stretch is shorter than before in every other kernel too (600.7 to 602.4, but for experiment 6 with its late piece), so none of the edits taken back here makes it; the kernel before has a single trace. It hid part of the seam's miss in the total.

## What to carry to other kernels

When work is moved off a queue to make room for the next stage, look for what else the next stage's first rows wait for: the transfer that was issued at the border, and each instruction ahead of them on the engine that the work was moved to. Two engines that slow each other down on the way to SBUF can't be costed as one engine's sum: here 0.78 of work that reads PSUM cost 0.2 a round, and one multiply-add more cost 0.15 in the chain instead of 0.40. A part that relieves the bound in the steady loop is to be priced in the opening and the tail too; the seventh tap's products gained 0.7 in three rounds, lost 1.0 in the first and another 1.0 in the tail.

## What the runs showed of the hardware

- While TensorE's first products took 0.85 each, the granted clock in the rows was 1.00 (the window from 16 to 17 us above). The record doesn't show this slow start; the products' own durations do.
- Later in the program the record and the durations go together. The length of one pause of TensorE doesn't tell whether the clock falls. In the opening it fell behind a pause of 1.13 (experiment 1) and of 1.29 (experiment 4), and stayed at 1.00 behind one of 1.32 (experiment 7). In a round it fell behind 2.46 (experiments 4 and 11), and once stayed behind 2.46 (experiment 7). In the seam it fell during a wait of 1.17 for row 1 in experiment 10; in experiment 11 the same wait was 0.82, and it stayed at 1.00.
- A power on two columns took 1.19 on GpSimd beside VectorE's chain, where the row without it had 0.73 [rows 8].
